# Eight tokens innermost in the M, U and S products, two more half sends on ScalarE, and a new order of every engine

**Profile.** The page is one execution under the profiler, slowest core; times in us unless marked ns, Lnnn a source line. Parts: engine busy times, 40 slices in busy tenths (PEclk is TensorE's granted clock), DMA queues, the critical chain, the costliest instruction groups (busy, mean ns, idle before and its releaser), DMA issues. The chain is left out here.

```text
span 209.0 us, 4758 instructions; the slowest of 8 cores (205.0 to 209.0 us)
## 1 busy us (share of the span) xinstructions
PE 192.4 (92%) x1396; PEld 173.7 (83%) x1396; DVE 149.9 (72%) x616; ACT 109.2 (52%) x313; POOL 112.7 (54%) x213
## 2 busy tenths in 40 slices
PE   2798999998999999799899999999989998999994
PEld 2498887987799898577787898989978998999993
DVE  6553764429889998899899999699949986426312
ACT  4379917546141064000002284996598768996662
POOL 5002899999999999899899558409000000000000
PEclk9969999999999999999999999999999999999999
DMA  4859937665648055175136506260520000000000
GB/s 100 218 202 293 297 143 178 162 142 141 141 108 217 1 152 154 27 192 147 43 86 180 141 0 172 65 170 0 150 54 2 5 13 0 3 0 2 3 25 13
DMA packets 21817, 21.63 MB, mean 103 GB/s; under 512 B 2720, under 2 KB 21152, under 8 KB 21536
## 3 DMA queue, kind: packets, MB, share of 16 engines
q1 hardware_dynamic: 17328, 18.32, 31.4%
q10 hardware_dynamic: 4464, 3.02, 6.0%
HBM read 6.39 MB, written 0.26 MB: 32 GB/s over the span
## 5 line engine op out<-in xcount | busy, mean ns | idle before, releaser
L932 ACT ACTIVATE late<-bank,vec 128x128 f32<-128x128 f32 x144 | 40.7, 375 | 9.7 <-PE bank L623 9.5
L623 PE MATMUL bank<-late,w 128*128 128x128 f32 x288 | 37.3, 278 | 0.8 <-DVE x_tok L1384 0.8
L623 PE MATMUL bank<-w,late 128*128 128x128 f32 x288 | 37.1, 277 | 0.2
L623 PEld LDWEIGHTS bank<-late,w 128*128 128x128 f32 x288 | 34.4, 192 | 1.4 <-DVE x_tok L1384 1.0
L623 PEld LDWEIGHTS bank<-w,late 128*128 128x128 f32 x288 | 34.2, 192 | 1.1 <-ACT late L932 1.1
L623 PE MATMUL bank<-ones_hd,ident 128*128 128x256 f32 x120 | 31.6, 396 | 3.8 <-POOL center L958 3.8
L1273 DVE TENSOR_REDUCE bank<-terms 128x8 f32<-128x72 f32 x128 | 29.5, 231 | 3.6 <-ACT terms L898 1.0
L1266 DVE TENSOR_TENSOR terms<-bank,moves 128x64 f32<-128x64 f32 x128 | 28.0, 219 | 5.0 <-DMA moves<-send 2.4
L623 PEld LDWEIGHTS bank<-ones_hd,ident 128*128 128x128 f32 x120 | 22.6, 198 | 7.3 <-POOL center L958 3.8
L562 POOL TENSOR_TENSOR m_terms<-send,ops 128x1024 f32<-128x1024 f32 x8 | 21.1, 2644 | 11.3 <-DMA ops<-send 8.1
L623 PE MATMUL bank<-mul,ones_hd 128*128 128x128 f32 (+2 forms) x72 | 24.6, 430 | 1.9 <-POOL mul L998 1.6
(11 more groups left out here) (171 smaller groups left out, 324.8 us busy)
## 6 DMA issues: line engine op xcount, KB each, us to landing
ops<-send SPq DMA_DIRECT2D x52, 128.0 KB, 2.6
...
```

Of the source, the lines that this page charges most:

```text
L623: return pe.matmul(out, lhs_t, rhs, start=start, stop=stop)
L932: act.activation(hid[n_ % 2][:, m, :], ps_ffn[n_ % 3][:, m * N:(m + 1) * N], ACT.Silu, bias=vec[:, BE1 + part * HB + m:BE1 + part * HB + m ...
```

**Timings so far.**

| | before |
|---|---|
| time, median | 210.57 us |
| lowest | 210.24 us |
| the profiled execution's own time | 210.74 us |
| its span (slowest core) | 209.0 us |
| spans of the 8 cores | 205.0 to 209.0 us |
| granted TensorE clock, mean | 0.991 |
| busy: PE, DVE, POOL, ACT | 192.4, 149.9, 112.7, 109.2 us |
| GpSimd in the page's 40 slices | 8 or 9 tenths in every slice from the fifth to the twenty-fifth, 0 from the thirty-second on |

**Reference program.**

```python
# L0_attn_x: (4, 1024, 128); 16 heads of 8; weights 128x128; FFN: 8 experts and a shared one, hidden 512, top 2
def step(S, ins):                                   # S: (batch, head, 8 v, 8 k)
    r_t, w_t, k_t, v_t, a_t, b_t = ins
    Sa = jnp.einsum('bhvk,bhk->bhv', S, a_t)
    S = S * jnp.exp(w_t)[:, :, None, :] + Sa[..., None] * b_t[:, :, None, :] + v_t[..., None] * k_t[:, :, None, :]
    o = jnp.einsum('bhvk,bhk->bhv', S, r_t)
    return (S, o)
_, o = jax.lax.scan(step, S0, (tm(r), tm(w), tm(k), tm(v), tm(a), tm(b)))
...
x = x + ga * (group_norm(o) * g @ W_o + b_o)        # r, w, k, v, a, b, g are projections of h = layernorm(x)
h = _layernorm(x, axis=-1) * (1 + cb) + sb
x = x + gb * (sum over 8 experts of weight * (silu(h @ We1[e]) @ We2[e]) + the shared expert)
```

**Change tried.** All three products (M and U on GpSimd, S on VectorE) walk their elements in another order. Before, the innermost index was the row k, of stride 256 elements in the operand `ops` or `moves`, and the result was written (for M and U) without gaps; the other operand stood still (M, U) or was read without gaps (S). Now the innermost index is the token l in the chunk: both operands (M, U) or the moves alone (S) are read in runs of 8 neighbours, and the result is written with a stride of 128 elements (M, U) or 16 elements (S). The elements and where they are stored stay the same. The second half of the K and Q send of tile 3 and of the M send of tile 4 moves from SyncE to ScalarE. And the order of every engine is new (nearly all of PLAN's lines; some are shown; the count of filler matmuls stays 60).

```diff
@@ PLAN @@
-    "act_send": [26.35, 34.86, 45.94],
+    "act_send": [26.65, 34.53, 44.88, 53.36],
-    "act_send_m": [39.21, 49.17, 58.9, 73.61],
+    "act_send_m": [37.82, 48.1, 58.15, 70.81, 80.42],
-    "dve_o": [100.34, 101.47, 119.85, 120.97, 141.45, 142.57, 155.23, 164.78],
+    "dve_o": [97.78, 98.91, 118.2, 119.33, 132.55, 139.67, 153.85, 161.57],
-    "dve_s": [97.89, 99.38, 112.8, 118.62, 132.5, 140.34, 154.14, 163.69],
+    "dve_s": [92.71, 96.82, 109.96, 117.24, 130.13, 138.45, 150.43, 160.5],
-    "pe_center": [102.72, 122.51, 144.11, 166.02],
+    "pe_center": [100.15, 120.63, 141.11, 162.82],
-    "pe_m": [35.83, 46.53, 56.26, 70.97, 79.07, 96.79, 114.51, 136.29],
+    "pe_m": [35.18, 45.35, 55.09, 68.17, 77.78, 93.36, 112.63, 133.29],
-    "pool_b2": [23.25, 30.93, 47.89, 52.84, 67.95, 89.3, 103.26, 125.53],
+    "pool_b2": [23.03, 30.56, 39.34, 54.25, 72.63, 90.17, 99.27, 121.72],
-    "pool_m": [32.53, 40.89, 53.11, 68.22, 76.32, 94.04, 111.76, 132.94],
+    "pool_m": [32.56, 42.09, 51.65, 65.65, 74.92, 90.63, 108.94, 129.68],
-    "pool_u": [35.14, 45.33, 59.21, 71.21, 84.41, 100.7, 119.14, 135.49],
+    "pool_u": [37.01, 44.69, 58.07, 69.59, 81.73, 99.94, 119.39, 132.41],
...
@@ -234,7 +234,7 @@
 
 
 ON_DVE = {"m": (), "u": (), "s": (4, 5, 6, 7), "msum": (), "usum": ()}
-BY_ACT = {"send": ((0, 1), (1, 1), (2, 1)), "send_m": ((0, 1), (1, 1), (2, 1), (3, 1))}
+BY_ACT = {"send": ((0, 1), (1, 1), (2, 1), (3, 1)), "send_m": ((0, 1), (1, 1), (2, 1), (3, 1), (4, 1))}
 ELSEWHERE = {"pool_m": "m", "pool_u": "u", "pool_s": "s", "pe_m": "msum", "act_m": "msum", "pe_u": "usum", "act_u": "usum"}
 
 
@@ -557,9 +557,9 @@
             else:
                 eng.wait_ge(ev("b_dec2"), t + 1)
                 b_from = region(t, B0)
-            pushed = bc(b_from.rearrange("p (c l o) -> p l c o", l=L, o=1), [128, L, C, K])
-            pulled = ops[t % 2][:, :, 0:N].rearrange("p k (c l) -> p l c k", l=L)
-            eng.tensor_tensor(m_terms[:, 0:L, :].rearrange("p l (c k) -> p l c k", k=K), pushed, pulled, ALU.mult).then_inc(made("m", t), 1)
+            pushed = bc(b_from.rearrange("p (c o l) -> p c o l", l=L, o=1), [128, C, K, L])
+            pulled = ops[t % 2][:, :, 0:N].rearrange("p k (c l) -> p c k l", l=L)
+            eng.tensor_tensor(m_terms[:, 0:L, :].rearrange("p l (c k) -> p c k l", k=K), pushed, pulled, ALU.mult).then_inc(made("m", t), 1)
 
         def u_product(eng, t):
             terms_free(eng, "u", t)
@@ -570,9 +570,9 @@
             else:
                 eng.wait_ge(ev("v_ready"), t + 1)
                 v_from = v[:, span(t)]
-            vals = bc(v_from.rearrange("p (c l o) -> p l c o", l=L, o=1), [128, L, C, K])
-            keys = ops[t % 2][:, :, N:2 * N].rearrange("p k (c l) -> p l c k", l=L)
-            eng.tensor_tensor(u_terms[:, :, :].rearrange("p l (c k) -> p l c k", k=K), vals, keys, ALU.mult).then_inc(made("u", t), 1)
+            vals = bc(v_from.rearrange("p (c o l) -> p c o l", l=L, o=1), [128, C, K, L])
+            keys = ops[t % 2][:, :, N:2 * N].rearrange("p k (c l) -> p c k l", l=L)
+            eng.tensor_tensor(u_terms[:, :, :].rearrange("p l (c k) -> p c k l", k=K), vals, keys, ALU.mult).then_inc(made("u", t), 1)
 
         def s_product(eng, t, part):
             some = slice(part * C // O_PARTS, (part + 1) * C // O_PARTS)
@@ -580,14 +580,14 @@
                 at = t * C + some.start
                 eng.wait_ge(ev("state_ready"), at + C // O_PARTS - 1)
                 eng.wait_ge(ev("state_masked"), 2)
-                st = ring[:, at % RING:at % RING + C // O_PARTS, :].rearrange("p c (o k) -> p c o k", o=1)
+                st = ring[:, at % RING:at % RING + C // O_PARTS, :].rearrange("p c (k o) -> p c k o", o=1)
             else:
                 eng.wait_ge(ev("state_copied"), others("s").index(t) * O_PARTS + part + 1)
-                st = state_own[:, own(t) * C:(own(t) + 1) * C, :].rearrange("p c (o k) -> p c o k", o=1)[:, some]
+                st = state_own[:, own(t) * C:(own(t) + 1) * C, :].rearrange("p c (k o) -> p c k o", o=1)[:, some]
             eng.wait_ge(ev(f"m_sent{t % 2}"), 16 * K * (t // 2 + 1))
             wait(eng, "o_ready", (own(t) - O_BUFS + 1) * O_PARTS)
-            pulled = moves[t % 2][:, :, 0:N].rearrange("p k (c l) -> p c l k", l=L)[:, some]
-            eng.tensor_tensor(o_terms[own(t) % O_BUFS][:, some, :, L:], bc(st, [128, C // O_PARTS, L, K]), pulled, ALU.mult)\
+            pulled = moves[t % 2][:, :, 0:N].rearrange("p k (c l) -> p c k l", l=L)[:, some]
+            eng.tensor_tensor(o_terms[own(t) % O_BUFS][:, some, :, L:].rearrange("p c l k -> p c k l"), bc(st, [128, C // O_PARTS, K, L]), pulled, ALU.mult)\
                 .then_inc(made("s", t), 1)
 
         block = ctx.enter_context(nc.Block())

```

More of the change, by code:

```diff
@@ L50 @@
 PLAN = {
-    "act_center": [103.43, 123.22, 144.82, 166.66],
+    "act_center": [100.87, 121.34, 141.82, 163.4],
     "act_cond": [3.85],
-    "act_dec": [12.27, 18.65, 22.63, 31.6, 42.37, 42.66, 69.83, 71.72],
-    "act_g": [31.43, 43.98, 56.14, 72.01],
-    "act_gate": [48.5, 69.11, 133.67, 143.81],
+    "act_dec": [12.27, 18.63, 22.76, 30.42, 40.55, 41.77, 61.53, 82.98],
+    "act_g": [29.21, 41.44, 57.51, 69.25],
+    "act_gate": [51.72, 52, 69.59, 139.81],
     "act_gates": [13.13],
-    "act_gn": [104.77, 124.81, 146.41, 168.41],
@@ L58 @@
[L58 to L64, removed]
-    "act_mix": [7.5, 7.78, 8.06, 8.33, 8.96, 9.24, 9.51],
-    "act_norm": [15.18, 22.23, 22.43, 34.12, 45.74, 51.73, 77.49, 77.68],
@@ L67 @@
[L67 to L73, removed]
-    "act_send": [26.35, 34.86, 45.94],
-    "act_send_m": [39.21, 49.17, 58.9, 73.61],
-    "act_silu": [114.43, 115.55, 117.74, 120.02, 126.43, 127.65, 131.62, 132.65, 134.38, 136.59, 141.59, 142.62, 148.03, 149.05, 153.02, 154.4,
-        155.42, 158.99, 160.12, 162.57, 163.68, 165.63, 170.03, 171.06, 175.02, 176.4, 177.43, 179.88, 181.98, 183.7, 185.55, 187.28, 189.12, 190.85,
-        192.7, 194.42],
@@ L79 @@
[L79 to L83, removed]
[6 rows of a table removed]
-    "dve_aggr": [5.11, 5.49, 5.94, 6.06, 9.98, 10.36, 10.74, 11.54],
@@ L91 @@
[L91 to L106, removed]
[5 rows of a table removed]
-    "dve_lnrec": [6.45, 12.07],
-    "dve_lnvar": [6.25, 11.87],
-    "dve_mask": [88.96],
@@ L115 @@
[L115 to L118, removed]
[6 rows of a table removed]
-    "dve_o": [100.34, 101.47, 119.85, 120.97, 141.45, 142.57, 155.23, 164.78],
-    "dve_og": [160.58, 188.43, 188.63, 197.36],
-    "dve_out": [161.04, 188.83, 189.03, 197.67],
[9 rows of a table removed]
-    "dve_rg": [52.21, 66.06, 89.11, 104.99],
-    "dve_rr": [50.17, 64.44, 86.76, 102.93],
@@ L139 @@
[L139 to L148, removed]
@@ L149 @@
-    "dve_rt_sum": [116.27, 139.56, 160.78, 182.21],
-    "dve_rt_top": [114.16, 137.03, 158.61, 180.02],
-    "dve_rt_tot": [116.78, 139.75, 160.97, 182.41],
-    "dve_rt_u": [117.19, 140.21, 162.23, 182.79],
-    "dve_rt_w": [117.77, 141.3, 162.71, 183.27],
-    "dve_s": [97.89, 99.38, 112.8, 118.62, 132.5, 140.34, 154.14, 163.69],
-    "dve_scores0": [57.44, 75.01, 91.07, 112.01],
-    "dve_scores1": [62.01, 63.15, 80.46, 81.13, 96, 98.99, 128.2, 129.65],
-    "dve_scores2": [69.78, 85.66, 107.05, 148.85],
@@ L158 @@
-    "dve_start": [0.9],
-    "dve_stat": [4.79, 5.18, 5.56, 5.75, 9.59, 10.05, 10.43, 10.81],
-    "dve_stat2": [108.31, 128.33, 149.66, 171.6],
-    "dve_var": [104.3, 124.08, 145.68, 167.72],
-    "dve_var2": [108.89, 129.36, 150.19, 172.1],
-    "dve_x2": [107.98, 128, 149.35, 171.28],
-    "dve_zero": [0.91],
-    "pe_center": [102.72, 122.51, 144.11, 166.02],
-    "pe_down": [116.52, 117.41, 120.72, 121.62, 128.5, 129.4, 133.16, 134.06, 138.3, 139.42, 145.45, 146.34, 149.92, 150.81, 154.19, 155.57, 156.6,
-        160.39, 161.51, 164.41, 166.25, 169.43, 171.21, 172.99, 176.2, 177.57, 179.58, 182.49, 183.38, 186.06, 186.95, 189.63, 190.53, 193.21, 194.1,
-        195.6],
@@ L169 @@
-    "pe_fill": [3.31, 4.16, 5.01, 6.63, 7.87, 20.04, 27.07, 27.51, 27.94, 28.38, 42.5, 42.93, 43.37, 48.54, 48.98, 54.06, 54.5, 55.16, 55.6, 58.27,
-        58.93, 59.36, 60.24, 60.67, 73.98, 74.42, 74.86, 81.08, 83.87, 84.31, 84.74, 85.18, 86.28, 89.11, 89.54, 89.98, 90.42, 91.49, 92.61, 93.05,
-        93.48, 93.92, 94.36, 94.79, 95.23, 95.67, 96.1, 98.8, 99.24, 99.67, 101.41, 101.85, 102.28, 104.03, 104.47, 108.61, 109.04, 109.48, 110.27,
-        110.71],
-    "pe_front": [9.11, 13.72, 17.46, 24.42, 32.48, 37.84, 66.84, 68.62],
@@ L174 @@
-    "pe_gates": [11.34],
-    "pe_gn": [105.13, 125.15, 147.23, 169.21],
-    "pe_hidden": [111.59, 112.71, 113.6, 118.74, 122.73, 123.85, 127.61, 130.29, 132.27, 135.17, 140.31, 141.2, 144.33, 147.46, 149.02, 151.79,
-        153.1, 157.71, 158.61, 159.5, 162.4, 163.52, 167.42, 168.31, 172.1, 173.89, 175.07, 178.47, 180.7, 181.59, 184.27, 185.17, 187.85, 188.74,
-        191.42, 192.31],
-    "pe_late": [10.89, 13.27, 16.79, 21.45, 28.82, 34.26, 52.72, 63.77],
```

(143 more changed lines are left out.)

**Estimate beforehand.** GpSimd, closely followed by VectorE, bounds the kernel up to the first own tile, TensorE behind it. Products 1.5, S 0.5, order 1.2 and sends about 0 sum to 3.2 us off 210.6: 207.4 us, range 203.8 to 211.0.

**Outcome.** New time over old: 0.9725, so faster.

The change made the kernel faster: 205.05 us in the median (204.88 to 205.13) against 210.5 us for the kernel before on the same chip, a ratio of 0.9725 with a 95% interval of 0.9701 to 0.975. The profiled execution took 204.88 us, its span on the slowest core is 203.0 us (the 8 cores: 199.0 to 203.0).

What follows compares the result with a forecast made beforehand.

Steps and rivals of the forecast that it cites:

- What bounds the kernel: GpSimd, closely followed by VectorE, until the first own tile's o, then TensorE; an earlier start moves the end almost one for one.
- M and U 0.2 us shorter each: GpSimd's M and U products, about 12 ahead of the first own tile's o: 2.4 us, perhaps 1.5 us let through.
- S at about 0.7 us a half: VectorE's S halves, 1052 ns before: about 0.7 us possible; mainly the first own tile's two count, 0.5 us.
- The new order by itself: GpSimd's order, bound before by work that the first own tile doesn't need: 1.2 us gained.
- The two half sends: Moving them off SyncE relieves it where GpSimd is saturated anyway: about 0.
- The other side: Strided writes cost GpSimd 0.4 us more for each of 12 products, about 215 us; slower by over 2%: 0.07.

**Why the prediction was right on the time and where its steps missed.**

The forecast was 207.4 us in a range of 203.8 to 211.0, with faster by over 2% at 0.31. Measured were 205.05 us, a ratio of 0.9725. The direction and the range held; the gain was 5.5 us and not 3.2.

**The main cause is joint.** Nothing was gained by any combination that was tried without the new order, nor by the new order alone: the new walk of the products alone 0.998 of the time before, the new order alone 0.9989, walk and sends in the old order 0.9993. With the new order, walk taken back gives 0.9885 and sends taken back 0.9871, against 0.9725 with everything, so each of them is worth 3.1 to 3.4 us there (2.4 to 2.7 us if the 0.9755 of a second run of the kernel after is taken). The new order is what lets through two things. First, the shorter products: from the start of tile 0's M product to that of tile 4's, 8 products of 0.26 us less each make 2.1 us, and the stretch went from 45.6 to 43.5 us with GpSimd idle for 0.1 us; in the old order the same saving became idle time (2.9 us instead of 0.5) and the stretch got no shorter (46.1 us). Second, the earlier K and Q rows of tile 5: the stretch from tile 4's M product to tile 5's went from 19.2 to 17.1 us with the split send, and stayed at 19.4 without it. In the old order GpSimd has 34 instructions in that stretch, 17.0 us of work with the new walk, and the rows were there before it was through with them (18.4 us with the split send, no wait); the new order leaves 30 of them there, 15.6 us, and so GpSimd waits for the rows, and a split send is felt.

**Step by step.**

- *What bounds the kernel: GpSimd up to the first own tile, then TensorE, passing an earlier start on one for one.* Held in the main. The first group-norm copy came 6.2 us earlier in the median of the 8 cores (110.4 to 104.3) and the end 7.2 us (207.95 to 200.75), in one profiled execution each; 1.7 us of both were there before the first M product, a moment that varies as much between kernels with the same early order. From the first group-norm copy to the end the kernel after took 1.1 us less (96.5 instead of 97.6); what made this was not found.
- *M and U 0.2 us shorter each, 2.4 us for 12 of them, and 1.5 us let through by a busy VectorE.* The duration was nearly right (0.26 us), the route was not. VectorE was not the limit up to tile 4's M product: it idled 11.0 us in that stretch in the kernel before and 8.2 us in the kernel after. What decides is whether the next step in GpSimd's fixed order is ready. Up to tile 4's M product nothing passed in the old order and all of it in the new one.
- *S at about 0.7 us a half instead of 1.05, 0.5 us in sum.* Missed. 1052 ns became 1042 ns. The comparison with a 256 element product at 413 ns was taken as a price for the strided read, but the new walk writes with a stride of 16 elements instead, and no run separates the two.
- *The new order by itself 1.2 us.* Missed as a term of a sum: alone it measured 0.1%, with the other parts in place about 5.6 us (0.9993 to 0.9725). It is a condition, not an amount. The reason given, that GpSimd did work that the first own tile doesn't need, was sound: three steps of tile 6 now stand behind tile 5's M product.
- *The two half sends about 0, because GpSimd is saturated anyway.* Missed, and this is the largest wrong step: about 3 us with the other two parts in place. In the old order, beside the new walk, the sends were indeed worth nothing. But the new order and the shorter products take GpSimd sooner to the one place where it has to wait, for the K and Q rows of tile 5, whose send stands behind tile 4's M send in SyncE's order, and a busy share of 28 of 30 us in the kernel before can't show that. With the sends put back GpSimd waited 2.0 to 3.2 us there, in the kernel after 0.8 to 1.8. Tile 3's half did in fact nothing: up to tile 4's M product both kernels took 43.5 us.
- *The other side, strided writes dearer than strided reads, 215 us.* Did not happen: 2644 ns to 2382 ns.

So three of the four terms of the sum were missed, and the fourth by its route: the sum took the parts one by one, and none of them has an amount of its own. The range was 7.2 us wide and held the time of the kernel before as well; that the measured time fell into it is in part luck.

**The clock as an amplifier.** Where the sends were put back, TensorE idled up to 3.0 us ahead of tile 5's M sums; on 5 of 8 cores the granted clock then went to 0.50 for 3.5 us or more (6.9 us on one of them), and 18 matmuls took 3.2 to 4.2 us instead of 2.25. From tile 5's M product to the first group-norm copy that cost 1.5 us in the median (10.9 against 9.4), of which 0.7 us came back behind it: the cores that had kept the clock took 96.6 us from there to the end, the others 95.9. The Trainium skill, "TensorE: Matmul & The Clock Gate", Part 1, states that the clock has two states, half and full rate, and that idleness puts the array back to the half rate; the trace of this kernel agrees, with 1.00 and 0.50 as its levels and mixed values only in stretches that contain a change. Two other kernels, on another chip, also show 0.81 on the cores of one die near the end. Five fillers in that gap held the clock at 1.00 on all cores and brought the 10.9 us to 9.3; that this also shortens the kernel was not confirmed (0.9868 of the kernel before against 0.9871, each to 0.01).

**What stays open.** The late order is worth about 3.3 us beyond the early one (the new order up to its 45 us mark, the old one behind it, gave 0.9883), or 2.7 us by the second run of the kernel after, and it lies in three stretches. From tile 4's M product to tile 5's it is 1.5 us, and there GpSimd's list is shorter by 4 instructions, 1.4 us. From tile 0's M product to tile 4's it is 0.8 us and behind the first group-norm copy 0.7 us; for these two the single steps can't be named. The sends alone in the old order were not tried, and the gain behind the first group-norm copy has no experiment of its own.
